# Weight rounding of the first feed-forward block split between VectorE and GpSimd in a two-layer kernel

### Which function is being tuned?

```python
def _quantized_matmul(x, w, scale):
    wq = w.astype(jnp.float8_e4m3fn).astype(x.dtype)
    y = jnp.einsum('bsi,io->bso', x, wq)
    return y * scale
gate = jax.nn.silu(_quantized_matmul(x, gate_w, gate_scale))
up = _quantized_matmul(x, up_w, up_scale)
fuse = gate * up
return _quantized_matmul(fuse, down_w, down_scale)
...
xn = _layernorm(x, axis=-1)
x = x + _L0_attn_ref(xn, ...) + _L0_ffn_ref(xn, ...)
```

### Which lines change?

Of the seven operations on a weight, the first (the exponent mask) and the last (the result) stay on VectorE; the five between them run on GpSimd, the absolute value and its limit 448 as a square and its limit 448 squared. The gate weight goes to GpSimd during the norm, up and down weights during queries and keys. VectorE masks a weight and later finishes it: the mask of the gate weight stands behind the norm's first split tile, and behind the feature blocks of rounds 0, 3 and 6 stand the finish of one weight and, in rounds 0 and 3, the mask of the next. Each weight has a semaphore of its own for its load.

```diff
@@ FirstNorm.sp
-            e.dma_start(tile[:], k.ins[name]).then_inc(self.rounding.loaded, 16)
+            e.dma_start(tile[:], k.ins[name]).then_inc(self.rounding.loaded[n], 16)
@@ FirstNorm.dve
                 e.tensor_tensor(self.xl[:, :, ts], self.pt[1 - t % 2][:], f32(self.xh[:, :, ts]),
                                 ALU.subtract).then_inc(self.xl_made, 1)
-                self.rounding.some(e, 1)
+                if t == 1:
+                    self.rounding.mask(e, 0)
@@ FirstNorm.pool
         e.memset(self.vals[:, :, :, HD:HD + 1], 1.0).then_inc(self.vals_clear, 1)
+        self.rounding.round(e, 0)
@@ QueriesAndKeys.dve
             f(e.tensor_tensor(fs[3][:], f2[:], f32(fs[1][:]), ALU.subtract))
-            self.rounding.some(e, 1)
-        self.rounding.some(e, None)
+            if n in (0, 3, 6):
+                self.rounding.finish(e, n // 3)
+                if n < 6:
+                    self.rounding.mask(e, n // 3 + 1)
+
+    def pool(self, e):
+        for n in range(1, 3):
+            self.rounding.round(e, n)
@@ SwiGLUWeights
-    def some(self, e, count):
-    def operations(self, e):
...
+    def mask(self, e, n):
+        e.wait_ge(self.loaded[n], 16)
+        if n:
+            e.wait_ge(self.rounded, n)
+        e.tensor_scalar(self.unit[:].bitcast(U32), self.raw[n][:].bitcast(U32), 0x7F800000, None,
+                        ALU.bitwise_and).then_inc(self.masked, 1)
+
+    def round(self, e, n):
+        w, unit, step = self.raw[n], self.unit[:], self.step
+        e.wait_ge(self.masked, n + 1)
+        step(e.tensor_scalar(unit, unit, 2.0 ** -6, 1.5 * 2.0 ** 20, ALU.max, ALU.mult))
+        e.wait_ge(self.steps, step.n)
+        step(e.tensor_tensor(w[:], w[:], unit, ALU.add))
+        e.wait_ge(self.steps, step.n)
+        step(e.tensor_tensor(w[:], w[:], unit, ALU.subtract))
+        e.wait_ge(self.steps, step.n)
+        step(e.tensor_tensor(unit, w[:], w[:], ALU.mult))
+        e.wait_ge(self.steps, step.n)
+        e.tensor_scalar(unit, unit, 448.0 ** 2, 3.0e38, ALU.is_gt, ALU.mult).then_inc(self.ready, 1)
+
+    def finish(self, e, n):
+        e.wait_ge(self.ready, n + 1)
+        e.scalar_tensor_tensor(self.out(n), self.unit[:], 3.0e38, self.raw[n][:], ALU.mult,
+                               ALU.add).then_inc(self.rounded, 1)
```

More of the change, by code:

```diff
@@ L526, in __init__ @@
         self.gs, self.us, self.dsc = k.sb("gs", [P, FC]), k.sb("us", [P, FC]), k.sb("dsc", [P, D])
-        self.loaded, self.scales_loaded, self.steps = k.sems("loaded scales_loaded steps")
-        self.left = None
+        self.scales_loaded, self.masked, self.steps, self.ready, self.rounded = k.sems(
+            "scales_loaded masked steps ready rounded")
+        self.loaded = [k.sem("loaded") for _ in range(3)]
+        self.step = Steps(self.steps)
     def scratch(self, k):
@@ new lines, in out @@
+    def out(self, n):
+        return (self.gw, self.uw, self.dw)[n][:].rearrange("p c f -> p (c f)")
+    def mask(self, e, n):
[16 more added lines that the diff above has]
+        e.tensor_scalar(unit, unit, 448.0 ** 2, 3.0e38, ALU.is_gt, ALU.mult).then_inc(self.ready, 1)
```

### Where does the old version spend its time?

How to read it: one execution, slowest core, us unless ns; L and a number is a source line. 1 busy time by engine, 2 the same in 40 slices (tenths; PEclk the granted TensorE clock), 3 DMA queues, 4 the chain that set the end, 5 groups by cost and what they waited for, 6 DMA issues and landing times. The chain is left out here.

```text
span 1917.7 us, 32118 instructions
## 1 busy us (share of the span) xinstructions
PE 1695.6 (88%) x10626; PEld 1182.1 (62%) x10626; DVE 1482.4 (77%) x3097; ACT 1236.2 (64%) x2770; POOL 709.7 (37%) x1334
## 2 busy tenths in 40 slices
PE   3989899999999888678879998887977899997998
PEld 3557544444444577566668876776865455545887
DVE  6767789999996358999997879999257789816654
ACT  2533377788877434788877678888542588865222
POOL 2002222222222215666666556666143111125532
PEclk9989899999999989898999999889987799988999
DMA  3374132223330100000000000000036223110001
GB/s 121 123 225 70 34 68 63 56 52 68 68 68 2 74 1 1 1 1 1 1 1 1 1 1 1 1 1 1 1 103 184 52 54 65 35 70 5 1 1 45
DMA packets 36132, 82.53 MB, mean 43 GB/s; under 512 B 9600, under 2 KB 11776, under 8 KB 34944
## 3 DMA queue, kind: packets, MB, share of 16 engines
q1 hardware_dynamic: 35968, 80.48, 17.0%
HBM read 52.79 MB, written 27.26 MB: 42 GB/s over the span
## 5 line engine op out<-in xcount | busy, mean ns | idle before, releaser
L1140 ACT ACTIVATE probs<-pss 128x512 f32<-128x512 f32 (+3 forms) x1152 | 481.6, 496 | 127.0 <-PE pss L1103 125.8
L848 DVE TENSOR_REDUCE negmax<-px 128x2 f32<-128x1024 f32 (+2 forms) x480 | 508.5, 1114 | 45.5 <-PE px L830 42.5
L1697 POOL TENSOR_SCALAR rp<-sw,tau 128x256 f32<-128x256 f32 x720 | 341.8, 508 | 7.2
L1207 POOL TENSOR_SCALAR_AFFINE_SELECT probs<-probs 128x512 f32<-128x512 f32 x192 | 120.4, 635 | 507.1 <-ACT probs L1140 507.1
L1103 PE MATMUL pss<-queries,keys 64*128 64x512 f32 (+3 forms) x1152 | 294.9, 395 | 6.9 <-ACT probs L1140 4.5
L830 PE MATMUL px<-keys,queries 63*128 63x512 f32 (+3 forms) x1152 | 265.6, 418 | 10.5 <-DVE negmax L848 10.5
L1103 PEld LDWEIGHTS pss<-queries,keys 64*128 64x128 f32 x1152 | 167.3, 190 | 152.8 <-ACT probs L1140 133.8
L1117 PE MATMUL po<-probs,vals 128*32 128x512 f32 (+3 forms) x2304 | 248.3, 507 | 0.4 <-POOL probs L1207 0.2
L1546 PE MATMUL pss<-again,sw 128*128 128x256 f32 x1024 | 244.1, 397 | 0.0
L1851 DVE BATCH_NORM_STATS2 st<-rp 128x6 f32<-128x512 f32 x360 | 229.6, 675 | 0.9 <-POOL rp L1697 0.9
L1546 PEld LDWEIGHTS pss<-again,sw 128*128 128x128 f32 x1024 | 203.1, 202 | 28.4
(11 more groups left out here) (371 smaller groups left out, 2643.1 us busy)
## 6 DMA issues: line engine op xcount, KB each, us to landing
queries<-rec_q SPq DMA_DIRECT2D x96, 128.0 KB, 3.5
keys<-rec_k SPq DMA_DIRECT2D x96, 128.0 KB, 3.6
queries<-rec_q SPq DMA_DIRECT2D x96, 64.0 KB, 3.5
keys<-rec_k SPq DMA_DIRECT2D x96, 64.0 KB, 3.5
rec_q<-fs SPq DMA_DIRECT2D x16, 256.0 KB, 4.5
rec_k<-fs SPq DMA_DIRECT2D x16, 256.0 KB, 4.6
rec_q<-vals SPq DMA_DIRECT2D x16, 256.0 KB
rec_k<-vals SPq DMA_DIRECT2D x16, 256.0 KB
```

Source lines behind the costliest of these rows:

```text
L848: return e.tensor_reduce(out, from_px, X_AXIS, ALU.max, negate=True)
L1140: e.activation(tl.probs[arg][:, w, :], tl.pss[scores % 3][:, 512 - width:512], ACT.Exp).then_inc(self.exp_made, 1)
L1697: x = e.tensor_scalar(self.rp[rp % 6][:, :, h], self.view(g, q)[:, h, :], -BIG, self.tau[r][:, 2 * q + h:2 * q + h + 1], ALU.min, ALU.max)
```

### How long did it take before?

| what | value |
|---|---|
| median of 3 runs | 1926.61 us (1920.51 to 1930.29) |
| profiled execution, first to last instruction | 1917.7 us |
| mean granted TensorE clock, as a share of full speed | 0.936 |
| TensorE busy | 1695.6 us (88%) |
| VectorE busy | 1482.4 us (77%) |
| ScalarE busy | 1236.2 us (64%) |
| GpSimd busy | 709.7 us (37%) |

### What happened to the run time?

Run time went up by 2.1%.

The changed kernel takes 1964.29 us (median of 6 runs, 1958.05 to 1967.20) against 1924.70 us of the kernel before, measured beside it. The ratio is 1.0208, with a 95% interval of 1.0186 to 1.0230: 39.6 us slower where about 7 us less was forecast.

What follows compares the result with a forecast made beforehand. VectorE was taken to bound the norm, and the stores queries and keys. Minus 8, plus 1.7 and minus 0.7 made about minus 7 us, giving 1919.5 us, range 1912.5 to 1929.

Steps and rivals of the forecast that it cites:

- The norm's loop shrinks by 8 us: First norm: with one mask left on VectorE, the loop shrinks to TensorE's need, about 24 us instead of 32: minus 8.
- GpSimd works beside VectorE: Norm: GpSimd finishes a weight begun at 25 near 43, before the stage ends near 46, even with some memory contention.
- A weight takes GpSimd 17.8 us: GpSimd's rounding of one weight: three two-input operations of 3.9 us and two one-input ones of 3.0, 17.8 us in all.
- the stores set the pace: Queries and keys: DMA engines move 226 GB/s in every later round, and VectorE waits 1.69 us for a store before a split.
- the five operations taken out return little: Queries and keys: five operations taken off VectorE mostly lengthen its waits for stores; no gain was counted.
- the last finish adds 1.7: Queries and keys: the last finishing operation, between the sixth and seventh feature blocks where VectorE ran without a wait, plus 1.7 us.
- an earlier start gives back 0.7: Queries and keys: stores that start a little earlier may give back 0.7 us.
- The strongest way to the other side: One-input GpSimd operations take 7.4 us, a weight 26.5; norm saves only 2, VectorE waits about 3: 1930 us; no separate chance.

### Why was the prediction wrong?

The main cause of the 39.6 us: VectorE and GpSimd exclude each other for most of VectorE's operations here, those that read two tensors from SBUF and those with one input at the fast rate (0.43 us for 512 elements). While one GpSimd instruction of 2.8 to 5.7 us runs, one VectorE instruction that should take 0.4 to 0.7 us waits inside its own duration for it to end. In queries and keys this stretched twelve VectorE operations by 36.5 us together. That stage grew by 35.3 us, of which 29.2 come with GpSimd's work: with that work cut to 16 of the 1536 columns, which leaves the weights unrounded but for these, the stage was still 6.2 us longer than before.

- **The norm's loop shrinks by 8 us once VectorE has only one mask left in it.** Without GpSimd's work it does, and by more: with that work cut to 16 columns the norm ended 10.9 us sooner (44.98 against 55.83). With it the norm ended 4.6 us later, because five normalising operations took 2.57 to 5.22 us in place of 0.41.
- **GpSimd works beside VectorE, with no more than some contention for memory.** This step failed. It was taken as a remark and given no price, while the gate weight's stay on GpSimd in the norm cost 13.0 us by the runs (1930.15 with that weight alone whole on GpSimd, 1917.18 with all three on 16 columns) and the other two weights the remaining 33.2 us. Ten GpSimd instructions that nobody waits for, put into the kernel before, cost 27.1 us by themselves.
- **A weight takes GpSimd 17.8 us, so it is ready in time.** It took 20.8 us (24.76 to 45.57). The operations with one input, estimated at 3.0 us from a 256-element row with minimum and maximum, took 5.46 and 5.38; those with two inputs, estimated at 3.9, took 3.44, 3.44 and 2.75. The conclusion held: no finish waited in the changed kernel.
- **In queries and keys the stores set the pace, so the five operations taken out return little, the last finish adds 1.7, an earlier start gives back 0.7.** That is a plus of 1 us. It counts one operation put in, while the change puts in five, three finishes and two masks of 7.2 us together, for the five of 8.0 us that it takes out. With GpSimd's work cut to 16 columns this part came out at plus 6.2 us (a start 10.9 us sooner left 4.7 at the feed-forward block), so this term was too small too; with the 10.9 of the norm it happened by luck to make nearly the same sum, 6.6 us measured against 7 forecast. In the changed kernel the premise itself fell: VectorE held the stores back, which ran at 82 and 100 GB/s in the two stalls against 226 before.
- **The strongest way to the other side: slow one-input operations on GpSimd delay the finishes, 1930 us.** The operations were indeed slower than scaled, but no finish waited; the slowdown came by another way and was 39.6 us, where this one would have cost 3.4 (1930 - 1926.6).

That it is exclusion and no shared rate is shown by cutting GpSimd's instructions: in 12 pieces, VectorE's two-input split took 0.69 to 0.83 us under GpSimd's work in place of 4.44, though GpSimd moved the same data at over half its rate. That run still took 1953.00 us, since GpSimd then needed 30.9 to 36.9 us a weight: the norm ended 12.2 us later than with 16 columns because GpSimd was not done, and VectorE's finishes waited 13.23 and 12.37 us for it. In 4 pieces the kernel took 1930.39 us, 7.8 more than the kernel before, where whole instructions cost 39.6.

The Trainium skill, page "SBUF — State Buffer", section "Who interferes with whom", states this as a rule: VectorE in a mode that uses both port pairs, or with two inputs from SBUF against a GpSimd instruction that reads SBUF, contends with GpSimd for one shared pair, which is an exclusive lock: whoever issues first has it for the whole instruction, and the other "fully blocks". The trace agrees: 5.13 us for a normalising operation xn of 0.41 under a GpSimd instruction of 5.46, and 3.23 us for a two-input operation of 0.69 under one of 2.81. It differs in one place: the first two-input split of each stall ended 0.8 us before GpSimd's instruction did, so it did not wait for the whole of it. The same section exempts a VectorE instruction with at most one input from SBUF outside those modes. The trace agrees there too: the subtraction xl, with its other input in PSUM, took 0.42 us at 24.91, under the GpSimd instruction of 5.46, and with GpSimd's work in 4 pieces every xl of the norm took 0.41 to 0.43 us.

What stays open: why queries and keys gave back 6.2 of the 10.9 us even with GpSimd nearly idle. The stores ran at 204 to 214 GB/s there against 226 before. It is not the earlier start, for with the gate weight whole on GpSimd and the other two on 16 columns this stage began 4.8 us later than before and was still 5.4 us longer. Whether it is the new places of the masks and finishes or the stores themselves, no run took apart.

### What carries over to other kernels?

Before moving elementwise work from VectorE to GpSimd, look at what VectorE does meanwhile: if its operations read two tensors from SBUF or run at the fast one-input rate, each GpSimd instruction holds up one of them for up to its whole length, and the move has a chance to pay where VectorE works from PSUM, waits for others, or is idle. In a trace such a stall has no idle time to show; look for operations whose duration is many times that of their twins and whose ends fall on the ends of another engine's instructions. If work has to go to GpSimd beside a busy VectorE, middle-sized pieces limit the loss: here 4 pieces cost 7.8 us over the kernel before, 12 pieces 29.2, whole instructions 39.6.

### What did the runs show of the hardware?

- GpSimd's cost goes by the form of the operation: over 1536 f32 elements, maximum and multiply in one instruction took 5.46 us, compare and multiply 5.38, an add of two tensors 3.44, a square of one tensor 2.75. So the one-input forms with two arithmetic steps were the dearest, where on VectorE they were the cheapest (0.94 us).
- The exclusion goes both ways. With GpSimd instructions that nobody needs added to the kernel before, the first of them started at 74.49, under a VectorE operation that ran until 75.97, and took 6.72 us; its twin at 90.22, beside one that ran until 90.68, took 5.69. Less the time for which VectorE's operation was still running (1.48 and 0.46 us) that is 5.24 and 5.23. In the changed kernel the same form started at 24.76 and 82.88 under VectorE operations that ran until 24.99 and 83.05; its 5.46 and 5.41 us are again 5.23 and 5.24 without that time.
- Small instructions are dear on GpSimd: the compare and multiply took 0.61 us for 128 columns (7.32 / 12), with VectorE waiting and nothing to hold it up, against 5.38 / 12 = 0.45 us as a share of the whole instruction.
